# Four graph layers in sixteen groups: the loop over the groups written out, and a new order of the parts on five engines

## The chip, the core and the metric

The kernel runs on one core of a Trainium2 chip. A core has five engines that run their own instruction streams in order: PE (TensorE, matrix products), DVE (VectorE), ACT (ScalarE), POOL (GpSimd) and SP (SyncE, which here only issues DMAs). They meet through semaphores. The metric is the device time in microseconds of one launch, the median of several runs.

## What is computed

The input is x with 64 graphs of 128 nodes and 256 features, and one matrix adj of 128 x 128. Four graph layers follow each other, each with a residual and a layer norm behind it, all in float32. Cut to what matters:

```
def _L0(x):  return (adj @ x) @ weight + bias
def _L1(x):  h = x @ W
             e = leaky_relu(h @ a1 + (h @ a2).T) * adj
             return elu(softmax(e) @ h + beta * h)
def _L2(x):  q, k, v = x @ w_qkv            # 8 heads of 32
             o = softmax(where(adj == 0, -inf, q @ k.T * scale)) @ v
             o = o @ w_proj + b_proj
             return o + layernorm(o) * gamma + beta
def _L3(h):  # three steps
             a = adj @ h
             z = sigmoid(a @ w3 + h @ u3 + b);  r = sigmoid(a @ w4 + h @ u3 + b)
             hv = tanh(a @ w5 + (r * h) @ u5 + b)
             h = (1 - z) * h + z * hv
for layer in (_L0, _L1, _L2, _L3):  x = layernorm(x + layer(x))
```

## The kernel before

The 64 graphs are worked in 16 groups of 4 (G = 4, NG = 16). Of a group all that lies between the layers stays in SBUF; x is loaded and the result stored once by SP. Products with weights are made in float32r as three products each: an operand is split into a part `_hi` (a copy by ACT) and the rest `_lo` (a subtraction by DVE), and helper `three` (L258 to L260) issues lo*hi, hi*lo and hi*hi. So nearly every product is followed by the same chain: PE writes PSUM, ACT copies to `_hi`, DVE makes `_lo`, PE goes on.

The work of a group is cut into parts, and each part has a function on its engine. The first letter of a part's name tells the stage:

- c: layers 0 and 1. `c_y` is adj @ x (L959), `c_yhi` (ACT) and `c_ylo` (DVE, L733) split it, `c_out0` multiplies by w0, `c_xb` (POOL, L422) puts bias to x into x1, `c_x1sum` adds the product to x1, `c_x1t` turns it, `c_h`, `c_s2`, `c_et`, `c_hp` are the products of layer 1.
- m: layer 2. `m_x2t` turns x2 into PSUM MP, `m_k`, `m_v`, `m_q`, `m_score`, `m_turn`, `m_mix`, `m_proj` are its products, `m_pnorm` (POOL, L440) scales the probabilities, `m_x2b` (POOL, L433) prepares a residual, `m_norm1` (DVE, L842) writes x3 and signals m_done, `m_keep` (POOL, L459) copies x3 to x3_kept for the last residual, `m_x3t` (PE, L953) turns x3, `m_ht` and `m_h0hi` (ACT, L572, L578) take it from MP.
- g: layer 3, six half steps numbered 0 to 5 (three steps by two blocks of features). Of half step n, `g_a.n` is adj @ h, `g_hu.n`, `g_r.n`, `g_z.n`, `g_v.n` and `g_u5.n` are six matrix instructions each, `g_rsum`, `g_rh`, `g_rlo` (DVE) and `g_rtanh`, `g_rhi` (ACT) make r * h for `g_u5`, `g_update.n` is three DVE instructions (L888, L891, L894) that make the new h, and `g_turn.n` turns it. `g_res`, `g_stats` (DVE), `g_rstd` (POOL) and `g_norm` (ACT) are the last residual and norm.

Nothing is scheduled when the kernel runs. Five strings at the head (TENSOR_ORDER, SCALAR_ORDER, VECTOR_ORDER, POOL_ORDER, SYNC_ORDER) list the parts of one iteration in order, and since each engine works its stream in order, these tables set everything. An entry `c_y.0+3` in iteration g means: part c_y, half 0, of group g + 3. So an iteration holds the last part of group g and earlier layers of groups g + 1, g + 2 and g + 3; the layers of up to four groups are interleaved. Parts whose group is outside 0 to 15 are left out. Function `run` issues the iterations: -4 to 0 written out, 1 to 11 as one loop on each engine (`iterate` is the engine's `Fori`, with g in a register), 12 to 15 written out.

Waits that matter below: `m_x3t` waits for m_done (both halves of `m_norm1`), and so does `m_keep`, which from group 1 on also waits for res_done of the group before (`g_res` reads x3_kept). `m_x2t` waits for `m_h0hi` of the group before, since both use MP. `c_out0` waits for both `c_ylo`. `g_turn.n` waits for `g_update.n`. `g_u5` waits for both `g_rlo` of its step.

## Time and profile before

| | us |
|---|---|
| median of three runs | 1582.06 |
| lowest and highest | 1580.98, 1585.13 |
| span of the profiled execution | 1581.0 (the lowest run) |
| PE busy | 1438.1 |
| DVE busy | 1300.8 |
| ACT busy | 1047.0 |
| POOL busy | 600.8 |

The views used are the page (busy time of the engines over the whole span), windows (busy time in stretches of the span), waits (who sat idle until whom, and for how long), the timeline (instructions with their start and length, and in brackets the idle time of the engine just ahead and who ended it), and single lines of the kernel with shortest, median and longest duration. A line number is that of the kernel before. "issue" as the one waited for means that the engine waited for nothing that the profile shows. PE, DVE, ACT and POOL are in order, so that a long instruction or wait holds all behind it.

### The profile page before, as it was taken

What the parts mean: (1) busy time and instruction counts of PE and PEld (TensorE: products, weight loads), DVE (VectorE), ACT (ScalarE), POOL (GpSimd) and SP (SyncE); (2) the same over time, 40 slices, a digit from 0 to 9 for tenths busy, and PEclk for the clock granted to TensorE, in tenths of its full rate; (3) what the DMA queues carried; (4) which work ended last, traced back from release to release, by engine and by line L of the source; (5) the groups of instructions that cost most, each with busy time, mean ns of one, the idle gap of its engine ahead of it and who ended that gap; (6) DMA issues with size and microseconds to landing.
All of it is one profiled execution on the core that took longest, in us unless ns stands there. A gap on an engine that the chain in (4) does not pass through costs nothing.

```text
span 1581.0 us, 28631 instructions
## 1 busy us (share of the span) xinstructions
PE 1438.1 (91%) x8768; PEld 1191.4 (75%) x8768; DVE 1300.8 (82%) x3824; ACT 1047.0 (66%) x2716; POOL 600.8 (38%) x843
## 2 busy tenths in 40 slices
...
DMA packets 41257, 39.23 MB, mean 25 GB/s; under 512 B 3776, under 2 KB 41152, under 8 KB 41152
## 3 DMA queue, kind: packets, MB, share of 16 engines
...
## 4 chain that ended last, share of the span: by engine, by line
PE 41%; DVE 32%; issue 13%; ACT 11%; POOL 1%; DVEq 0%; DMA 0%; ACTq 0%; SPq 0%; POOLq 0%
PE MP L258 4%; DVE r_lo L876 4%; PE MP L260 4%; PE MP L259 4%; DVE x L842 3%; PE GP L258 3%; PE GP L959 3%; ACT p L545 3%; PE GP L260 3%; PE GP L259 3%; DVE p L803 3%; PE GQ L258 3%; PE GQ L259 2%; PE GQ L260 2%; DVE rt L870 2%
## 5 line engine op out<-in xcount | busy, mean ns | idle before, releaser
L440 POOL TENSOR_TENSOR p<-p,prd 128x512 f32<-128x512 f32 x128 | 163.5, 1292 | 307.2 <-DVE prd L813 307.2
L545 ACT ACTIVATE p<-p,pnm 128x128 f32<-128x128 f32 x512 | 199.2, 395 | 33.2 <-DVE pnm L807 32.8
L258 PE MATMUL GP<-a_lo,w_hi 128*128 128x512 f32 x384 | 156.3, 407 | 0.0
L260 PE MATMUL GP<-a_hi,w_hi 128*128 128x512 f32 x384 | 151.9, 396 | 0.0
L259 PE MATMUL GP<-a_hi,w_lo 128*128 128x512 f32 x384 | 151.8, 395 | 0.0
L803 DVE CUSTOM_DVE_ANT_0 p<-MP,mask 128x128 f32<-128x128 f32 x512 | 117.8, 285 | 15.6 <-issue 15.6
L389 POOL TENSOR_TENSOR gln_ve<-gln_mv,eps 128x4 f32<-128x4 f32 x16 | 3.2, 203 | 330.9 <-DVE gln_mv L714 330.9
L545 ACT ACTIVATION_READ_ACCUMULATOR p<-p,pnm 128x1 f32 x512 | 98.5, 192 | 0.0
L605 ACT ACTIVATE zt<-zt,bias_z 128x512 f32<-128x512 f32 x96 | 68.9, 717 | 43.6 <-DVE zt L881 43.2
L258 PE MATMUL CP<-w_lo,c_hi 128*128 128x256 f32 (+1 forms) x256 | 77.9, 304 | 19.3 <-DVE c_lo L733 17.8
L860 DVE TENSOR_TENSOR rt<-GP,hu 128x512 f32<-128x512 f32 x96 | 66.3, 690 | 35.3 <-PE GP L260 33.6
L590 ACT ACTIVATE hu<-GQ 128x512 f32<-128x512 f32 x96 | 55.4, 591 | 55.2 <-PE GQ L260 55.2
L876 DVE TENSOR_TENSOR r_lo<-rt,r_hi 128x512 fp32r<-128x512 f32 x96 | 87.3, 922 | 2.7 <-ACT r_hi L600 2.3
L870 DVE SCALAR_TENSOR_TENSOR rt<-rt,ht 128x512 f32<-128x512 f32 x96 | 89.2, 941 | 0.4 <-ACT rt L595 0.4
L258 PE MATMUL GP<-r_lo,u_hi 128*128 128x512 f32 x192 | 78.9, 411 | 11.1 <-DVE r_lo L876 11.0
L612 ACT ACTIVATE hv<-GP,bias_v 128x512 f32<-128x512 f32 x96 | 65.3, 680 | 32.0 <-PE GP L260 31.2
L595 ACT ACTIVATE rt<-rt,bias_r 128x512 f32<-128x512 f32 x96 | 68.6, 714 | 25.3 <-DVE rt L860 25.3
L260 PEld LDWEIGHTS GP<-a_hi,w_hi 128*128 128x128 f32 x384 | 72.1, 188 | 17.0
L259 PEld LDWEIGHTS GP<-a_hi,w_lo 128*128 128x128 f32 x384 | 72.2, 188 | 16.3
L258 PEld LDWEIGHTS GP<-a_lo,w_hi 128*128 128x128 f32 x384 | 72.2, 188 | 16.2 <-DVE a_lo L854 0.4
L258 PE MATMUL GQ<-h_lo,u_hi 128*128 128x512 f32 x192 | 79.4, 413 | 2.3 <-DVE hv L906 1.8
L854 DVE TENSOR_TENSOR a_lo<-GP,a_hi 128x512 fp32r<-128x512 f32 x96 | 64.5, 686 | 20.3 <-ACT a_hi L585 20.2
...
## 6 DMA issues: line engine op xcount, KB each, us to landing
kd_both<-k_both SPq DMA_DIRECT2D x128, 128.0 KB, 2.6
...
```

The source lines that it names most:

```text
L258: pe.matmul(dst, lhs[0], rhs[1], start=start, stop=False)
L259: pe.matmul(dst, lhs[1], rhs[0], start=False, stop=False)
L260: return pe.matmul(dst, lhs[0], rhs[0], start=False, stop=stop)
L440: pool.tensor_tensor(p, p, prd[b % 2][:, block_heads(k_)].unsqueeze(2).to_broadcast((128, HB, N)), ALU.mult).then_inc(sc_norm, 1)
L545: last = act.activation(p[:, h_, :], p[:, h_, :], ACT.Exp, bias=pnm[b % 2][:, h_:h_ + 1], scale=SCALE, accum_out=pden[b % 2][:, h_:h_ + 1])
L595: act.activation(rt[:, k_, :, :], rt[:, k_, :, :], ACT.Tanh, bias=bias_r[:, k_:k_ + 1], scale=0.5).then_inc(r_tanh, 1)
L605: act.activation(zt[:, k_, :, :], zt[:, k_, :, :], ACT.Tanh, bias=bias_z[:, k_:k_ + 1], scale=0.5).then_inc(z_tanh, 1)
L612: act.activation(hv[:, k_, :, :], feat(GP)[:, k_, :, :], ACT.Tanh, bias=bias_v[:, k_:k_ + 1]).then_inc(hv_tanh, 1)
L803: last = dve.tensor_tensor_reduce(p[:, h_, :], heads(MP)[:, h_, :], mask[:, :], 1.0, LOWEST, ALU.add, ALU.max, pmax[b % 2][:, h_:h_ + 1])
L860: dve.tensor_tensor(rt[:, k_, :, :], feat(GP)[:, k_, :, :], hu[:, k_, :, :], ALU.add).then_inc(r_sum, 1)
L870: dve.scalar_tensor_tensor(out=rt[:, k_, :, :], in0=rt[:, k_, :, :], scalar=1.0, in1=before(n)[:, k_, :, :], op0=ALU.add, op1=ALU.mult).th ...
L876: dve.tensor_tensor(rlo[:, k_, :, :], rt[:, k_, :, :], rhi[:, k_, :, :], ALU.subtract).then_inc(rh_lo, 1)
```

## The change

Two edits. First, `run` no longer makes a loop: iterations 1 to 11 are also written out, on all engines. That takes three lines out of the kernel, so that lines behind it stand three lower. The same parts are issued as before.

Second, all five tables are new. They hold the same parts for the same groups, in another order and cut at another point of the cycle (hence the other numbers behind the plus signs). The layer 0 parts `c_y`, `c_yhi` and `c_ylo` of the next group now stand in the last gate step of a group, and the ScalarE and VectorE tables give them four groups ahead.

```diff
 TENSOR_ORDER = """
-    c_y.0+3 m_x3t+1 g_a.0+1 g_a.1+1 m_x2t.0+2 m_x2t.1+2 c_y.1+3 g_turn.4+0 g_turn.5+0 m_k.0+2 m_k.1+2
...
+    g_hu.5+0 g_r.5+0 g_z.4+0 g_z.5+0 g_v.4+0 g_v.5+0 g_u5.4+0 g_u5.5+0 c_out0.0+3 m_x3t+1 g_a.0+1 g_a.1+1
+    g_turn.4+0 m_x2t.0+2 m_x2t.1+2 c_out0.1+3 g_turn.5+0 m_k.0+2 m_k.1+2 g_hu.0+1 m_v.0+2 m_v.1+2 m_q.0+2
...
 POOL_ORDER = """
-    c_xb+3 g_rstd+0 m_x2b+2 m_keep+1 c_rstd.0+3 c_rstd.1+3 m_pnorm.0+2 m_pnorm.1+2 m_pnorm.2+2 m_pnorm.3+2
...
+    m_rstd.3+1 m_keep+1 c_xb+3 m_x2b+2 c_rstd.0+3 g_rstd+0 c_rstd.1+3 m_pnorm.0+2
 """
-SYNC_ORDER = "c_load+4 m_spread.0+2 g_store+0 m_spread.1+2"
+SYNC_ORDER = "m_spread.1+2 c_load+4 m_spread.0+3 g_store+1"
...
             for g in range(-most, 1):
                 iteration(g)
-            with iterate(1, NG - most) as g:
-                iteration(g)
-            for g in range(NG - most, NG):
+            for g in range(1, NG):
                 iteration(g)
```

**PE, where x3 of a group is done.** The rows before start with the end of `g_u5.5`; CP<-adjt_s,xin is `c_y.0`, MP<-ident,x `m_x3t`, GP<-adjt_s,x `g_a.0` and `g_a.1`, the next MP<-ident,x `m_x2t`, then `c_y.1`, GQ<-ident,ht `g_turn.4` and `.5`, and MP<-f_lo,wk_hi the start of `m_k.0`.

```order
L260 MATMUL GP<-r_hi,u_hi 128x512
L959 MATMUL CP<-adjt_s,xin 128x128 x4
L953 MATMUL MP<-ident,x 128x128 x8
L959 MATMUL GP<-adjt_s,x 128x128 x8
L953 MATMUL MP<-ident,x 128x128 x8
L959 MATMUL CP<-adjt_s,xin 128x128 x4
L1130 MATMUL GQ<-ident,ht 128x128 x8
L258 MATMUL MP<-f_lo,wk_hi 128x512
```

In the change the same place is this, from the end of `c_out0.0` to the start of `c_out0.1` (CP<-w_lo,c_hi):

```order
L257 MATMUL CP<-w_lo,c_hi 128x256
L258 MATMUL CP<-w_hi,c_lo 128x256
L259 MATMUL CP<-w_hi,c_hi 128x256
L950 MATMUL MP<-ident,x 128x128 x8
L956 MATMUL GP<-adjt_s,x 128x128 x8
L1127 MATMUL GQ<-ident,ht 128x128 x4
L950 MATMUL MP<-ident,x 128x128 x8
L257 MATMUL CP<-w_lo,c_hi 128x256
```

`c_out0.0` stands ahead of `m_x3t` where `c_y.0` stood, `g_turn.4` stands between `g_a.1` and `m_x2t`, and `c_out0.1` between `m_x2t` and `g_turn.5`. The whole `c_y` is further up, ahead of `g_hu.4`.

**POOL, the same place.** The first row is the end of `m_rstd.3`; x<-xin,b_s is `c_xb`, the four gln rows `g_rstd`, x2b<-x,lbeta_s `m_x2b` and x_kept<-x,one `m_keep`.

```order
L395 TENSOR_TENSOR mln_mr<-mln_nm,mln_rs 128x2
L422 TENSOR_TENSOR x<-xin,b_s 128x1024
L389 TENSOR_TENSOR gln_ve<-gln_mv,eps 128x4
L390 TENSOR_TENSOR gln_nm<-gln_mv,minus_one 128x4
L392 TENSOR_TENSOR gln_rs<-gln_ve,minus_half 128x4
L395 TENSOR_TENSOR gln_mr<-gln_nm,gln_rs 128x4
L433 TENSOR_TENSOR x2b<-x,lbeta_s 128x1024
L459 TENSOR_TENSOR x_kept<-x,one 128x1024
```

And in the change:

```order
L392 TENSOR_TENSOR mln_mr<-mln_nm,mln_rs 128x2
L456 TENSOR_TENSOR x_kept<-x,one 128x1024
L419 TENSOR_TENSOR x<-xin,b_s 128x1024
L430 TENSOR_TENSOR x2b<-x,lbeta_s 128x1024
L386 TENSOR_TENSOR cln_ve<-cln_mv,eps 128x2
L387 TENSOR_TENSOR cln_nm<-cln_mv,minus_one 128x2
L389 TENSOR_TENSOR cln_rs<-cln_ve,minus_half 128x2
L392 TENSOR_TENSOR cln_mr<-cln_nm,cln_rs 128x2
L386 TENSOR_TENSOR gln_ve<-gln_mv,eps 128x4
L387 TENSOR_TENSOR gln_nm<-gln_mv,minus_one 128x4
L389 TENSOR_TENSOR gln_rs<-gln_ve,minus_half 128x4
L392 TENSOR_TENSOR gln_mr<-gln_nm,gln_rs 128x4
```

`m_keep` comes first and `c_xb` behind it; `c_rstd.0` (the cln rows) and then `g_rstd` follow `m_x2b`.

**ACT, ahead of the first gate step.** hu<-GQ is `g_hucopy`, f_hi<-MP `m_qhi`, hv<-hv,gln_mr,gln_rs `g_norm`, p,pden<-p,pnm `m_exp`, rt<-rt,bias_r `g_rtanh`, x<-x,cln_mr,cln_rs `c_norm0`.

```order
L538 ACTIVATE f_hi<-MP 128x512 x2
L590 ACTIVATE hu<-GQ 128x512
L473 ACTIVATE hv<-hv,gln_mr,gln_rs 128x256 x4
L545 ACTIVATE p,pden<-p,pnm 128x128 x4
L595 ACTIVATE rt<-rt,bias_r 128x512
L473 ACTIVATE x<-x,cln_mr,cln_rs 128x256 x2
```

And in the change:

```order
L587 ACTIVATE hu<-GQ 128x512
L535 ACTIVATE f_hi<-MP 128x512 x2
L470 ACTIVATE x<-x,cln_mr,cln_rs 128x256 x2
L470 ACTIVATE hv<-hv,gln_mr,gln_rs 128x256 x4
L592 ACTIVATE rt<-rt,bias_r 128x512
L587 ACTIVATE hu<-GQ 128x512
L597 ACTIVATE r_hi<-rt 128x512
```

`g_norm` still stands ahead of `g_rtanh.0`, now directly; `m_exp.0` is behind it and `c_norm0.0` ahead of both.

## Rows read from the trace of the kernel before

**Rows 1.** The page: its head, and busy time of the engines.

```profile
span 1581.0 us, 28631 instructions
...
PE 1438.1 (91%) x8768; PEld 1191.4 (75%) x8768; DVE 1300.8 (82%) x3824; ACT 1047.0 (66%) x2716; POOL 600.8 (38%) x843
```

**Rows 2.** Windows: stretch, length, busy us of engines (instructions), PE clock, DMA share.

```profile
0.00:127.72 127.72, 68.74 (x384) 57.16 (x384) 71.27 (x252) 54.97 (x162) 47.47 (x78) 0.77 0.20 57
...
220.43:310.81 90.38, 87.77 (x548) 73.38 (x548) 79.91 (x239) 64.67 (x169) 37.73 (x52) 1.00 0.10 24
...
310.81:401.05 90.24, 87.86 (x548) 73.42 (x548) 80.07 (x238) 64.77 (x169) 37.87 (x52) 1.00 0.10 25
...
401.05:494.31 93.26, 88.40 (x548) 73.23 (x548) 81.17 (x238) 64.73 (x169) 37.63 (x52) 1.00 0.09 23
...
1240.70:1333.90 93.20, 88.40 (x548) 73.24 (x548) 81.13 (x238) 64.71 (x169) 37.78 (x52) 1.00 0.09 23
...
1333.90:1422.07 88.17, 86.97 (x540) 72.38 (x540) 77.73 (x239) 63.45 (x167) 35.19 (x51) 1.00 0.08 19
...
1502.20:1581.00 78.80, 56.42 (x269) 44.32 (x268) 45.48 (x81) 34.44 (x56) 4.87 (x9) 0.91 0.04 14
```

**Rows 3.** Waits of PE in two periods: us in total, times, longest us.

```profile
PE MP L953 <- DVE x L842: 2.4, 2, 1.2
PE MP L953 <- ACT h_hi L578: 0.7, 2, 0.3
PE MP L1058 <- DVE k_both L818: 0.6, 2, 0.4
PE MP L258 <- DVE k_both L818: 0.6, 2, 0.3
PE GP L258 <- DVE r_lo L876: 0.2, 1, 0.2
```

**Rows 4.** Waits of DVE over the whole span.

```profile
DVE c_lo L733 <- issue: 46.2, 10, 4.7
```

**Rows 5.** Timeline of DVE: start, us, line, operation [idle before <- for whom].

```profile
323.76 1.29 DVE L733 TENSOR_TENSOR c_lo<-CP,c_hi 128x512 fp32r<-128x512 f32 x2 [1.42 <-ACT c_hi L480]
...
883.65 1.29 DVE L733 TENSOR_TENSOR c_lo<-CP,c_hi 128x512 fp32r<-128x512 f32 x2 [4.59 <-issue]
```

**Rows 6.** Timeline of DVE: x3 of three groups.

```profile
122.97 4.75 DVE L842 TENSOR_SCALAR x<-on,mln_rs,mln_mr 128x256 f32<-128x256 f32 x2 [1.01 <-POOL mln_mr L395]
...
863.95 3.49 DVE L842 TENSOR_SCALAR x<-on,mln_rs,mln_mr 128x256 f32<-128x256 f32 x4
...
1420.69 1.38 DVE L842 TENSOR_SCALAR x<-on,mln_rs,mln_mr 128x256 f32<-128x256 f32 x4
```

**Rows 7.** Timeline of POOL: its three long products of one period.

```profile
864.61 2.36 POOL L422 TENSOR_TENSOR x<-xin,b_s 128x1024 f32<-128x1024 f32 x1 [0.19 <-issue]
...
888.34 2.40 POOL L433 TENSOR_TENSOR x2b<-x,lbeta_s 128x1024 f32<-128x1024 f32 x1
...
890.70 1.89 POOL L459 TENSOR_TENSOR x_kept<-x,one 128x1024 f32<-128x1024 f32 x1
```

**Rows 8.** Timeline of PE: m_x3t and m_x2t at two boundaries.

```profile
127.77 1.97 PE L953 MATMUL MP<-ident,x 128*128 128x128 f32 x8 [16.43 <-DVE x L842]
...
867.50 1.10 PE L953 MATMUL MP<-ident,x 128*128 128x128 f32 x8 [1.29 <-DVE x L842]
...
870.71 1.06 PE L953 MATMUL MP<-ident,x 128*128 128x128 f32 x8 [0.33 <-ACT h_hi L578]
```

**Rows 9.** Two lines of DVE over the span: duration ns min/median/max.

```profile
L842 DVE TENSOR_SCALAR x<-on,mln_rs,mln_mr x64: 398/408/2536, 121.2 to 1501.8; 128x256 f32<-128x256 f32 x64
...
L891 DVE SCALAR_TENSOR_TENSOR hv<-zt,hv x96: 692/692/694, 166.1 to 1568.5; 128x512 f32<-128x512 f32 x96
```

**Rows 10.** Timeline of DVE and of PE in a last gate step.

```profile
948.84 0.69 DVE L860 TENSOR_TENSOR rt<-GP,hu 128x512 f32<-128x512 f32 x1 [0.33 <-PE GP L260]
...
958.43 1.05 PE L959 MATMUL CP<-adjt_s,xin 128*128 128x128 f32 x8
```

More of the change, by code:

```diff
@@ L40 @@
 TENSOR_ORDER = """
-    c_y.0+3 m_x3t+1 g_a.0+1 g_a.1+1 m_x2t.0+2 m_x2t.1+2 c_y.1+3 g_turn.4+0 g_turn.5+0 m_k.0+2 m_k.1+2
-    g_hu.0+1 m_v.0+2 m_v.1+2 m_q.0+2 m_q.1+2 c_out0.0+3 g_hu.1+1 g_r.0+1 m_score.0+2 c_out0.1+3
-    m_score.1+2 g_r.1+1 g_z.0+1 m_score.2+2 g_v.0+1 g_z.1+1 m_score.3+2 c_x1t.0+3 c_x1t.1+3 g_v.1+1
-    g_u5.0+1 g_u5.1+1 m_turn.0+2 m_turn.1+2 c_h.0+3 c_h.1+3 g_turn.0+1 m_mix.0+2 c_h.2+3 g_a.2+1
-    g_turn.1+1 m_score.4+2 c_h.3+3 m_score.5+2 g_hu.2+1 g_a.3+1 m_turn.2+2 c_s2+3 g_hu.3+1 m_turn.3+2
@@ L46 @@
-    g_r.2+1 g_r.3+1 m_mix.1+2 g_z.2+1 m_score.6+2 c_et+3 m_score.7+2 g_v.2+1 c_hp.0+3 g_v.3+1 g_u5.2+1
-    m_turn.4+2 m_turn.5+2 g_z.3+1 m_mix.2+2 g_u5.3+1 g_turn.2+1 m_turn.6+2 m_turn.7+2 c_hp.1+3 m_mix.3+2
-    g_a.4+1 m_proj.0+2 g_turn.3+1 m_proj.1+2 g_a.5+1 g_hu.4+1 g_hu.5+1 g_r.4+1 g_r.5+1 g_v.4+1 g_z.4+1
-    g_z.5+1 g_v.5+1 g_u5.4+1 g_u5.5+1
+    m_q.1+1 g_hu.1+0 g_r.0+0 m_score.0+1 g_r.1+0 m_score.1+1 g_z.0+0 m_score.2+1 g_v.0+0 g_z.1+0 g_u5.0+0
+    c_x1t.0+2 c_x1t.1+2 g_v.1+0 m_score.3+1 g_u5.1+0 g_turn.0+0 m_turn.0+1 c_h.0+2 m_turn.1+1 c_h.1+2
@@ new lines @@
+    g_a.2+0 m_mix.0+1 c_h.2+2 g_turn.1+0 m_score.4+1 c_h.3+2 m_score.5+1 g_a.3+0 g_hu.2+0 c_s2+2 m_turn.2+1
+    m_turn.3+1 g_r.2+0 g_hu.3+0 g_r.3+0 m_mix.1+1 g_z.2+0 m_score.6+1 m_score.7+1 g_v.2+0 g_u5.2+0
+    m_turn.4+1 c_et+2 m_turn.5+1 g_z.3+0 c_hp.0+2 m_mix.2+1 c_hp.1+2 g_v.3+0 g_u5.3+0 m_turn.6+1 m_turn.7+1
+    g_turn.2+0 m_mix.3+1 g_a.4+0 g_turn.3+0 m_proj.0+1 g_a.5+0 m_proj.1+1 c_y.0+3 c_y.1+3 g_hu.4+0 g_r.4+0
+    g_hu.5+0 g_r.5+0 g_z.4+0 g_z.5+0 g_v.4+0 g_v.5+0 g_u5.4+0 g_u5.5+0 c_out0.0+3 m_x3t+1 g_a.0+1 g_a.1+1
@@ L63 @@
+    m_ohi.3+2 g_hhi.2+1 g_hhi.3+1 c_eluexp.1+3 g_hncopy.3+1 g_ahi.4+1 g_ahi.5+1 m_norm0.0+2 c_yhi.0+4
+    g_hucopy.4+1 c_yhi.1+4 c_norm1.0+3 g_rtanh.4+1 g_hucopy.5+1 m_norm0.1+2 g_rtanh.5+1 g_rhi.4+1 g_rhi.5+1
+    g_vtanh.4+1 g_ztanh.4+1 c_norm1.1+3 g_ztanh.5+1
 """
 VECTOR_ORDER = """
-    c_ylo.0+3 c_ylo.1+3 g_stats+0 m_qlo.0+2 m_qlo.1+2 c_x1sum.0+3 c_stats.0+3 m_max.0+2 g_rsum.0+1
-    c_x1sum.1+3 c_stats.1+3 m_max.1+2 g_rsum.1+1 g_zsum.0+1 g_rh.0+1 m_max.2+2 g_rh.1+1 m_prd.0+2
-    m_prd.1+2 g_rlo.0+1 g_rlo.1+1 m_max.3+2 c_x1lo.0+3 g_zsum.1+1 c_x1lo.1+3 g_update.0+1 g_update.1+1
```

40 lines of the change are left out of this document (20 added, 20 removed).

## Prediction, made before the change was run

> **What bounds the kernel now.** I read the page first, then the windows, then who waits for whom. The page says that TensorE is busy for 1438 of 1581 us [rows 1]; vector work follows with 1301. I cut the span where x3 of a group is finished (the end of the four L842 instructions); from there the next group's gate steps can start. I call that moment the boundary of a group, and the stretch between two of them a period. There are 16 boundaries: the first at 127.72, the last at 1502.20. The windows [rows 2] give three kinds of period. Two straight-written ones take 90.38 and 90.24 us. The ten from 401.05 to 1333.90, in which the written loop jumps back, take 932.85 us, 93.29 each. The last full one, straight again, takes 88.17. Fill (127.72) and drain (78.80) stand outside.
>
> TensorE sets the period: in the two straight periods all its idle time for a named engine is 4.5 us, 2.25 a period [rows 3]: 1.2 for x (L842), 0.35 for h_hi, two of 0.3 for k_both, 0.1 for r_lo. The other 88 us are matmuls and their changes of form. So no order can bring a period far below 88.0.
>
> **The loop is removed.** At each jump VectorE stands still for 4.6 us with nothing to wait for: 46.2 us in 10 times [rows 4]. In the timeline it is the 4.59 us ahead of c_lo (L733) at 883.65; at the same place in the straight period the engine waits 1.42 us, for ScalarE [rows 5]. TensorE needs that c_lo for c_out0.0, and the stall then travels on to r_lo. The price of all jumps and register instructions, on all engines, is the difference of the periods and not the stall: 93.29 - 90.24 = 3.05 us, ten times, **30.4 us**. The other side of the trade would be that streaming straight code costs something. The periods of 90.38 and 88.17 us are straight code with the same number of matmuls (548 and 540), and show no such loss, so I add nothing.
>
> The Trainium skill ("Runtime: NRT & Kernel Launch", Instruction fetch mechanics) says that a taken branch outside the fetched pages forces a fetch, while sequential code streams nearly hidden. By that rule the whole difference goes as well; the trace agrees, with the 4.59 us above and its absence in the straight periods.
>
> **The boundary.** What moves there: m_keep goes ahead of c_xb on POOL, c_y.1 and c_out0.0 go ahead of m_x3t on PE, c_yhi and c_ylo go into the last gate step, g_turn.4 comes right behind g_a.1.
> Before, c_xb (L422, 2.36 us) starts at 864.61 in the midst of L842 (863.95, four instructions, 3.49 us) [rows 6, 7]. One of the 64 L842 took 2.54 us against a median of 0.41 [rows 9]: it sat until POOL was done. At the boundary of 1422.07 there is no c_xb left to do, and the four take 1.38 us [rows 6]. So L842 loses 2.1 us at 13 boundaries, and m_x3t waits 1.29 us for it [rows 8]. In the change, POOL stands in m_keep, which needs m_done, until L842 is over, so the collision is gone.
> Is L842 in time then? VectorE enters the last step when the first r product is done, at 948.84, and m_x3t is free to go at 959.4 (c_y.0 starts at 958.43 and lasts 0.9) [rows 10]. L842 ended at 960.71, 11.9 us after 948.84. Now it is 11.9 - 2.1 + 1.2 (two c_ylo put in) = 11.0. PE has in that stretch one part more behind the first r (g_hu.5, 1.4 us) and c_out0.0 (1.4) in place of c_y.0 (0.9): 10.6 + 1.9 = 12.5. So x is 1.5 us early, and the 1.2 us wait goes at 13 boundaries: **15.6 us**. As a cross-check, the 88.17 us period lacks c_y.0 (0.9) and the wait (1.2): 88.2 + 0.9 = 89.1 = 90.3 - 1.2.
> What is late next is h_new for g_turn.4. Its three vector instructions need 2.1 us from L842's end, PE needs 0.9 + 1.9 us for m_x3t and g_a to get there, and x is early: no wait. g_turn.4 (0.45 us) covers the 0.35 us for h_hi ahead of m_x2t.
> The vector work displaced: each c_ylo (2 x 0.6) still lies in time in which VectorE waits elsewhere; it is busy for 80 of 90 us [rows 2].
>
> **The small waits.** The h_hi wait and the two for k_both make 0.95 us a period [rows 3]. m_turn.6 now has c_hp.1 and g_v.3 (2.4 us) more ahead of it, m_proj.0 has g_turn.3 (0.45); all three should go. New waits can come, and no row prices them. Two places are thin. g_u5.0 has lost 2.3 us of cover (c_x1t, g_v.1 and m_score.3 now stand behind it, m_score.1 is new under it), while the vector chain up to g_rlo.1 is shorter by a similar amount (m_max.2, m_prd and g_zsum stand behind it, so the products of m_pnorm no longer meet it); I count 0.2 us of slack. c_hp.0 waits for c_etcopy, which stands behind m_exp.6; I count 0.4 us late. From below it is zero. From above the nearest wait is the 1.29 us of [rows 8]; I take 0.55 a period, near the small waits of [rows 3]. Net 0.4 us in 14 periods: **5.6 us**, between 0.95 x 14 = 13 and (0.95 - 1.5) x 14 = -8.
>
> **The fill.** The first boundary has the same collision, worse: two L842 took 4.75 us, where two free ones take 0.7, since c_xb and m_x2b both ran. That is **4.0 us**. PE waits 16.43 us there [rows 8]; c_y.1 and c_out0.0 (0.9 + 1.4) of a later group now lie in that wait: **2.3 us**. The drain is one group's chain; its parts are the same, I leave it at 78.8.
>
> **Sum.** 1581.0 (the profiled execution; its span is its time, 1580.98, the lowest of three runs with median 1582.06) - 30.4 - 15.6 - 5.6 - 6.3 = 1523.1. The median stands 1.1 us above: **1524 us**.
>
> **Rivals.**
> A, the forecast: 1512 to 1536.
> B, all small waits go without new ones, and restarts behind them too: another 0.55 x 14 = 8 us and some: 1500 to 1512. For it: VectorE gains some 3 us of blocked time a period. Against it: 88 us is hard ground.
> C, new waits eat the order's gain. Place: g_u5.0 or c_hp.0, at 1.5 us a period: 1524 + 0.95 x 14 = 1537, up to 1556. For it: ScalarE and VectorE queues are in order and thin there.
> D, the change doesn't do what it says: straight code of sixteen groups stalls the fetch now and then, at 4.59 us each. If each period had half of one, 1524 + 32 = 1556. Against it: the straight periods of before.
> E, slower. In the change g_norm stands ahead of g_rtanh.0 on ScalarE, and waits for g_rstd, which stands on POOL behind m_keep, c_xb, m_x2b and c_rstd.0. m_keep waits for the g_res of the group before (res_done), which comes 8 us behind the boundary; from there 1.9 + 2.4 + 2.4 us [rows 7] and two small norms of 1.3 and 1.6 us lie ahead of g_norm, 17.9 in all, and g_rtanh.0 could start at 20. Its input (g_r.0, then g_rsum.0) I count at 19 to 20 from the parts ahead of it. Each us more that POOL is late goes through r to g_u5.0 and to PE. It decides from (1587 - 1524) / 14 = 4.5 us a period: then 1587 and more. Against it: POOL's long products meet only vector instructions that read PSUM or one SBUF tile.
> F: m_keep, c_xb and m_x2b start right at the boundary and meet g_update.4 and .5. These (L888, L891, L894) took 0.69 us at most in 96 times [rows 9], and no row has them beside a long POOL product. Were each blocked as L842 was, h_new.5 would be 5.9 us late and PE would lose about 4: 1524 + 4 x 13 = 1576. Against it: the res_done wait keeps POOL 8 us away.
> The Trainium skill ("SBUF — State Buffer", Who interferes with whom) states that a VectorE instruction with two SBUF inputs is blocked for the whole of a GpSimd one that reads SBUF. By that rule the updates would pay just this if F's order of events came; for L842 the trace agrees, 2.54 us against 0.41.
>
> **Chances.** A 0.55, B 0.12, C 0.17, D 0.05, E 0.05, F 0.03, no difference for a reason that I do not see 0.03. The range 1500 to 1552 takes A, B and most of C, 0.82. Faster by over 0.3% (what a measurement of this kernel can tell from no change): A to D and F, 0.92; within it 0.03; slower 0.05.
>
> **What would show it.** Loop: no wait of VectorE on "issue" ahead of c_lo, all middle periods alike. Boundary: every L842 near 0.41 us, no PE wait on it; POOL's m_keep starts some 8 us behind it. Small waits: PE idle time for named engines under 1.9 us a period, periods of 88.0 to 89.2. E would show as ScalarE waiting ahead of g_norm and PE ahead of g_u5.0 for r_lo; D as "issue" waits in straight code. What would make me wrong most easily is a thin chain in the middle of the period that I did not walk.

## The result, and the profile after

The changed kernel takes 1495.05 us (median of four runs, 1493.11 to 1496.48), the kernel before 1583.6 beside it. The ratio is 0.943, with an interval of 0.940 to 0.945. The forecast was 1524, with a range from 1500 to 1552: right in direction, 29 us too high, and the result lies under the range. Lines stand three lower than before: L839 is what L842 was.

The page and the windows of the changed kernel, cut at the end of the L839 instructions as those of before [rows 2] were at L842:

```profile
span 1494.6 us, 27313 instructions
...
PE 1411.4 (94%) x8768; PEld 1194.3 (80%) x8768; DVE 1227.9 (82%) x3824; ACT 1037.6 (69%) x2716; POOL 567.2 (38%) x843
```

```profile
0.00:123.74 123.74, 72.14 (x404) 60.03 (x404) 71.13 (x254) 55.88 (x164) 41.93 (x76) 0.81 0.21 59
209.95:296.73 86.78, 86.34 (x550) 73.70 (x549) 75.57 (x239) 64.19 (x170) 35.48 (x52) 1.00 0.10 25
817.46:904.22 86.76, 86.32 (x550) 73.69 (x549) 75.60 (x239) 64.17 (x170) 35.51 (x52) 1.00 0.10 26
1251.23:1337.56 86.33, 84.42 (x527) 70.75 (x525) 74.43 (x237) 63.57 (x169) 35.19 (x52) 1.00 0.08 20
1416.08:1494.60 78.52, 57.23 (x269) 44.18 (x268) 45.58 (x82) 33.86 (x56) 4.89 (x9) 0.91 0.04 14
```

Where the 86.4 us between the two profiled executions went: the fill fell by 4.0 (127.72 to 123.74), the first period by 6.5 (92.71 to 86.21), the thirteen periods behind it by 74.0 (1201.64 to 1127.61), the last period by 1.6, the drain by 0.3. Of the 74.0 I had forecast 30.4 for the loop and about 21 for the order. A period is now 86.76 us, under the 88 which I had called hard ground.

Timelines of the changed kernel (start, length, engine, operation, idle time ahead) at two boundaries, VectorE first, GpSimd behind:

```profile
123.00 0.74 DVE L839 TENSOR_SCALAR x<-on,mln_rs,mln_mr 128x256 f32<-128x256 f32 x2 [1.17 <-POOL mln_mr L392]
...
903.16 1.06 DVE L839 TENSOR_SCALAR x<-on,mln_rs,mln_mr 128x256 f32<-128x256 f32 x3
```

```profile
913.04 1.90 POOL L456 TENSOR_TENSOR x_kept<-x,one 128x1024 f32<-128x1024 f32 x1 [9.74 <-DVE hv L903]
914.89 2.40 POOL L419 TENSOR_TENSOR x<-xin,b_s 128x1024 f32<-128x1024 f32 x1
917.25 2.39 POOL L430 TENSOR_TENSOR x2b<-x,lbeta_s 128x1024 f32<-128x1024 f32 x1
```

The collision of [rows 6] and [rows 7] is gone, and the copy product waits 9.74 us for the last residual (L903) and starts 8.8 us behind the boundary at 904.22. The first pair takes 0.74 us where it took 4.75.

TensorE at the boundary, and all that it waits for by name in nine periods (300 to 1100 us) of the changed kernel:

```profile
904.82 1.04 PE L950 MATMUL MP<-ident,x 128*128 128x128 f32 x8
905.69 1.95 PE L956 MATMUL GP<-adjt_s,x 128*128 128x128 f32 x16
907.48 0.60 PE L1127 MATMUL GQ<-ident,ht 128*128 128x128 f32 x4
907.98 1.06 PE L950 MATMUL MP<-ident,x 128*128 128x128 f32 x8
```

```profile
PE MP L1063 <- ACT pt L551: 4.0, 9, 0.4
```

No bracket is left at m_x3t and m_x2t [rows 8]. One wait is left in a period, 0.45 us ahead of the fourth m_mix.

### The profile page after: what moved, and what is told of

It is laid out like the page before. It is cut to its first block, busy times and chain, and to the rows that moved or that the text cites. A ratio compares the mean times of both kernels' runs of the same rounds, so it can differ in the third digit from the quotient of the medians.

```text
span 1494.6 us, 27313 instructions
## 1 busy us (share of the span) xinstructions
PE 1411.4 (94%) x8768; PEld 1194.3 (80%) x8768; DVE 1227.9 (82%) x3824; ACT 1037.6 (69%) x2716; POOL 567.2 (38%) x843
## 4 chain that ended last, share of the span: by engine, by line
PE 86%; DVE 6%; ACT 4%; issue 2%; DMA 1%; POOL 1%; SPq 0%; ACTq 0%; DVEq 0%; POOLq 0%
PE GP L257 8%; PE GP L258 8%; PE GP L259 8%; PE MP L257 6%; PE MP L259 6%; PE MP L258 6%; PE GQ L257 6%; PE GQ L258 6%; PE GQ L259 6%; PE GP L956 5%; PE MP L1055 3%; PE MP L1063 2%; PE CP L257 2%; PE GQ L1127 2%; PE CP L1006 2%
## 5 line engine op out<-in xcount | busy, mean ns | idle before, releaser
L437 POOL TENSOR_TENSOR p<-p,prd 128x512 f32<-128x512 f32 x128 | 133.3, 1042 | 363.1 <-DVE prd L810 363.1
L609 ACT ACTIVATE hv<-GP,bias_v 128x512 f32<-128x512 f32 x96 | 65.3, 680 | 86.5 <-PE GP L259 86.4
L386 POOL TENSOR_TENSOR cln_ve<-cln_mv,eps 128x2 f32<-128x2 f32 x64 | 26.8, 419 | 200.2 <-DVE cln_mv L711 200.2
L257 PE MATMUL CP<-w_lo,c_hi 128*128 128x256 f32 (+1 forms) x256 | 81.2, 317 | 17.6 <-DVE c_lo L730 16.2
L885 DVE TENSOR_TENSOR hv<-hv,ht 128x512 f32<-128x512 f32 x96 | 66.2, 689 | 31.1 <-ACT hv L609 31.1
L867 DVE SCALAR_TENSOR_TENSOR rt<-rt,ht 128x512 f32<-128x512 f32 x96 | 69.2, 721 | 24.9 <-ACT rt L592 24.9
L456 POOL TENSOR_TENSOR x_kept<-x,one 128x1024 f32<-128x1024 f32 x16 | 30.3, 1897 | 144.2 <-DVE hv L903 143.3
L257 PE MATMUL GQ<-a_lo,w_hi 128*128 128x512 f32 x192 | 78.9, 411 | 0.3 <-ACT hu L587 0.3
L888 DVE SCALAR_TENSOR_TENSOR hv<-zt,hv 128x512 f32<-128x512 f32 x96 | 66.5, 693 | 15.0 <-ACT zt L602 6.1
L597 ACT ACTIVATE r_hi<-rt 128x512 fp32r<-128x512 f32 x96 | 60.3, 628 | 26.5 <-DVE rt L867 26.5
```

What stands on the lines that cost most here:

```text
L257: pe.matmul(dst, lhs[0], rhs[1], start=start, stop=False)
L437: pool.tensor_tensor(p, p, prd[b % 2][:, block_heads(k_)].unsqueeze(2).to_broadcast((128, HB, N)), ALU.mult).then_inc(sc_norm, 1)
L609: act.activation(hv[:, k_, :, :], feat(GP)[:, k_, :, :], ACT.Tanh, bias=bias_v[:, k_:k_ + 1]).then_inc(hv_tanh, 1)
L867: dve.scalar_tensor_tensor(out=rt[:, k_, :, :], in0=rt[:, k_, :, :], scalar=1.0, in1=before(n)[:, k_, :, :], op0=ALU.add, op1=ALU.mult).th ...
L885: dve.tensor_tensor(v_, v_, h_, ALU.subtract).then_inc(hv_diff, 1)
L888: dve.scalar_tensor_tensor(out=v_, in0=zt[:, k_, :, :], scalar=1.0, in1=v_, op0=ALU.add, op1=ALU.mult).then_inc(hv_scaled, 1)
```

## The experiments

They were measured in four sets, each beside the kernel before, whose median was 1584.4, 1586.6, 1584.1 and 1585.1 us; a ratio is to the kernel before in its own set. A difference of a few us between runs of different sets is no finding by itself. "Straight" below means written out.

### 1. The loop alone, the tables alone

```diff
-            with iterate(1, NG - most) as g:
-                iteration(g)
-            for g in range(NG - most, NG):
+            for g in range(1, NG):
                 iteration(g)
```

The old tables with this edit alone:

> The tables of before, only the loop written out. The price of the jumps was taken as the difference of the periods: 3.05 us ten times, so a span of 1581.0 - 30.4 = 1550.6, all middle periods alike at 90.24 and no wait of VectorE on issue ahead of c_lo. If straight code stalled the fetch (rival D), the periods would be uneven and the span above 1556. If the jumps had been cheap and the order did all, the span would stay near 1581.

Measured 1554.7 us, ratio 0.982 (0.979 to 0.984). The steady periods are 90.10 us and no wait on "issue" is left ahead of c_lo. TensorE's waits in nine of them (300 to 1100 us), on which the step-by-step account below rests:

```profile
PE MP L953 <- DVE x L842: 11.0, 9, 1.2
PE MP L953 <- ACT h_hi L578: 3.0, 9, 0.3
PE MP L1058 <- DVE k_both L818: 2.9, 8, 0.4
PE MP L258 <- DVE k_both L818: 2.2, 8, 0.3
```

From the second to the fifteenth boundary it takes 1169.8 us, 31.8 less than before, and the medians of the set differ by 29.7: the forecast's loop term of 30.4, confirmed for the old tables.

The new tables with the loop kept (the reverse of that edit in the changed kernel):

> The five new tables, with the loop kept. If the two edits add up, 1494.6 + 30.4 = 1525. Rival: the jump of VectorE now falls behind g_rsum.0, into the r chain that feeds g_u5.0; its 4.6 us would reach PE nearly whole: 86.8 + 4 = 91 us a period in the ten periods with a jump, 1494.6 + 42 = 1537. If the jump is hidden at its new place, 1495 to 1505.

Measured 1497.85 us, ratio 0.946 (0.944 to 0.949): the third case. Periods are 86.98 us, and keeping the loop costs 3 us in all. So the two edits don't add up, and the question became why a loop that costs 30 us in one program is free in the other. The timeline of VectorE in this kernel, whose loop jumps back between these two parts:

```profile
925.07 0.69 DVE L859 TENSOR_TENSOR rt<-GP,hu 128x512 f32<-128x512 f32 x1 [0.88 <-PE GP L259]
925.78 0.29 DVE L802 CUSTOM_DVE_ANT_0 p<-MP,mask 128x128 f32<-128x128 f32 x1
```

No stop at all. The DMA view tells the two apart. Its rows give the queue, packets, MB and share of the engines. A looped period of the kernel before (401.05 to 494.31):

```profile
q1 hardware_dynamic: 2208, 2.10, 8.8%
q14 instruction: 5, 0.04, 0.1%
```

The same view of the run above, 818.45 to 905.41:

```profile
q1 hardware_dynamic: 2208, 2.10, 9.5%
```

The second queue has nothing. Five packets of 8 KB are fetched again in each period of the kernel before, three of them around the stop: they start at 878.95, 881.92 and 884.31, and VectorE stands still from 879.06 to 883.65. How many instructions a packet holds follows from straight code: the changed kernel moves 71 packets of 16 KB on one instruction queue and 71 of 8 KB on the other, its trace has 18179 instructions of TensorE and 9134 of all other engines, and that makes 256 and 129 for a packet. So I take 128 for one of 8 KB. Both loops are as long (316 and 317 VectorE instructions in the compiled stream); they only lie elsewhere.

### 2. The same loop, moved in its code

```diff
+            for n in range(24):
+                dve.memset(filler[:, n:n + 1], 0.0)
             rest(0, WEIGHTS[0:1])
```

> The kernel before, tables and loop untouched, with 24 one-column memsets of a tile that nobody reads put ahead of VectorE's first subtraction. They cost under 2 us once, in a stretch where VectorE waits for the first loads; all they do is to shift where VectorE's loop lies in its code, by 24 instructions. Why look: in the profile of the kernel before, a steady period moves 5 packets of 8 KB on an instruction queue (128 instructions each), three of them within 879 to 886 us, where VectorE stands still for 4.59 us; with the new tables and the loop kept there is none in any steady period, and no such stop. Both loops hold nearly as many VectorE instructions (283 and 286), but they begin 21 and end 24 instructions apart. Theory P (the place of the code in its 128-instruction pieces decides): the packets and the 4.59 us stops go, the period falls from 93.27 to about 90.1 (that of the old tables written out), ten times, so 1584 - 30 = 1554, between 1550 and 1560. Rival O (what stands beside the jump in the order decides: in the old tables it comes where VectorE has no slack): packets and stops stay, 1582 to 1587.

Measured 1553.6 us, ratio 0.981 (0.977 to 0.984), against 1554.7 for the straight version. The period is 90.33, and the DMA view of it (400.10 to 490.41) shows no instruction queue. Twenty-four memsets that nobody needs are worth the whole of my loop term. The next two tried rules on the new tables:

> The new tables with the loop kept (1497.9 us), with 104 one-column memsets ahead of VectorE's first subtraction: with them VectorE's loop begins and ends in its 128-instruction pieces where that of the kernel before does (within 3 instructions). They take about 7 us once, in the fill, of which VectorE waits at least some; up to 5 us of the result may be that. Theory P: 5 instruction packets in each steady period again, and a stop of VectorE of 3 to 5 us at the jump, which now stands between a rt sum (L859) and the first row maxima (L802), some 20 us behind the boundary; TensorE is behind it by some 2 us of slack in the scores and 0.5 us at r_lo, so a period grows by 2 to 4 us, ten times: 1518 to 1540. Rival O (the place in the order hides the jump): no packets, or packets and no stop that TensorE feels: 1498 to 1503.

Measured 1486.6 us, ratio 0.937 (0.935 to 0.940), outside both expectations: no packets, and faster than the changed kernel itself (that is section 5).

> The new tables with the loop kept (1497.9 us), with 235 one-column memsets ahead of VectorE's first subtraction into a tile laid out behind all others, so that no tile moves. With the four runs with a loop so far one rule fits on the place of VectorE's loop: it refetches in each period where the loop touches three blocks of 256 instructions (counted with some 25 to 40 instructions that stand ahead of the kernel's own), and not where it lies in two. The kernel before begins its loop at VectorE instruction 725 and ends it at 1008 (213 and 240 within a block of 256), refetching; the same shifted by 24 (749 to 1032), the new tables (746 to 1032) and these shifted by 104 (850 to 1136) don't. Here it is 981 to 1267, or 213 to 243 within a block. Theory P (the block rule): 5 instruction packets of 8 KB in each steady period, a stop of VectorE of 4 us or so at the jump, between the rt sum and the first row maxima, and TensorE loses 2 to 4 us of it in each of 11 periods: 1520 to 1542; up to 10 us of fill on top, as the memsets take 14 us of VectorE ahead of its first work. Rival O (in the new order the jump costs nothing wherever the code lies): steady periods of 87.0, 1498 and up to 10 us of fill.

Measured 1497.7 us, ratio 0.945 (0.943 to 0.947), periods 86.98, no packets: the rule with blocks of 256 instructions, so counted, fell. The positions in it were too low, since some instructions of the kernel are two of the stream. With positions from the compiled stream, where the loop of the kernel before runs from 841 to 1157, two more:

> The kernel before, tables and loop untouched, with 128 one-column memsets ahead of VectorE's first subtraction, into a tile laid out behind all others (no tile moves). In the compiled VectorE stream the loop then runs from instruction 969 to 1285; in the kernel before it is 841 to 1157 (five packets of 8 KB and a stop of 4.6 us in each period), with 24 memsets 865 to 1181 (none). If what counts is where the loop lies within pieces of 128 instructions (8 KB, the size of the packets), the packets and the stop are here as before: period 93.27, 1584 and up to 7 us of fill. If it is where it lies within blocks of 256, or in the whole stream, they may be gone: period 90.33, 1554 and up to 7.

Measured 1586.2 us, ratio 1.0005 (0.999 to 1.002): five packets a period, 46.1 us on "issue", periods of 93.27, as before.

> The new tables with the loop kept (1497.9 us) and 230 one-column memsets (into a tile behind all others, no tile moves) ahead of VectorE's first subtraction. In the compiled VectorE stream the loop runs from 1097 to 1414: modulo 128 and modulo 256 that is 73 to 6 and 73 to 134, against 73 to 5 and 73 to 133 in the kernel before, closer than the run with 235 memsets (1102 to 1419, no packets). If the place within 128 or 256 instructions alone sets it, the packets come back, and then the run tells what the stop costs under the new order: VectorE stops some 4 us between the rt sum and the first row maxima, TensorE has 0.5 to 2 us of slack to it: 2 to 4 us more in each of 11 periods, 1520 to 1542. If not (no packets), 1495 to 1499, and where the stop comes from beyond 'the loop's place in the old program' stays open.

Measured 1550.4 us, ratio 0.978 (0.975 to 0.980). The packets are back (843.85 to 935.74):

```profile
q1 hardware_dynamic: 2208, 2.10, 9.2%
q14 instruction: 5, 0.04, 0.1%
```

VectorE's timeline at the jump, between the same two parts as above (the memset belongs to the row maxima), and what TensorE waits for over the span (total, times, longest):

```profile
863.48 0.69 DVE L862 TENSOR_TENSOR rt<-GP,hu 128x512 f32<-128x512 f32 x1 [0.88 <-PE GP L260]
869.51 0.06 DVE L707 MEMSET unused<- 128x1 f32 x1 [5.33 <-issue]
```

```profile
PE MP L258 <- DVE pmax L805: 29.4, 11, 2.9
...
PE GP L258 <- DVE r_lo L878: 11.1, 8, 1.5
```

VectorE stands for 5.33 us, and TensorE passes most of it on: 2.9 us for the row maxima (their read frees MP), 1.5 for r_lo. Periods are 91.87 or 92.9 us, 4.9 to 5.9 more than without the packets, and the run is 52.6 us slower than with the loop 230 instructions earlier. My 2 to 4 us were too low.

The seven looped placements, by where the loop starts and ends within 128 instructions of the VectorE stream:

| run | start, end | packets in a period | us |
|---|---|---|---|
| before | 73, 5 | 5 | 1582 to 1587 (medians) |
| old tables, +128 | 73, 5 | 5 | 1586.2 |
| new tables, +230 | 73, 6 | 5 | 1550.4 |
| new tables, +104 | 75, 8 | 0 | 1486.6 |
| new tables, +235 | 78, 11 | 0 | 1497.7 |
| old tables, +24 | 97, 29 | 0 | 1553.6 |
| new tables | 99, 32 | 0 | 1497.9 |

What is shown: the place of the loop decides, a shift by 128 instructions changes nothing, and the switch lies between 73 and 75 at the start or 6 and 8 at the end. That the pattern repeats at a fraction of 128 already is not excluded by these seven places. Whether the start or the end counts, and why a loop that reaches a little further into its last piece escapes, is not shown. The Trainium skill ("Runtime: NRT & Kernel Launch", Instruction fetch mechanics) says that only a branch to a target outside the two fetched pages must wait for a fetch. The runs agree that a taken branch can be free; the 16 KB (256 instructions) that it gives for a page fit the packets of TensorE's queue, but not the 8 KB packets here, nor the stop that stays after a shift of 128 instructions; for VectorE the measurement decides.

So for a well placed loop the straight code is worth nothing (1553.6 against 1554.7) to 3 us (1497.85 to 1495.05), for a badly placed one 30 us under the old order and 55 under the new (1550.4 to 1495.05). At equal bad placement the tables alone bring 1585.1 to 1550.4.

### 3. The boundary

The changed kernel with c_xb ahead of m_keep again:

```diff
-    m_rstd.3+1 m_keep+1 c_xb+3 m_x2b+2 ...
+    m_rstd.3+1 c_xb+3 m_keep+1 m_x2b+2 ...
```

> The changed kernel with c_xb put back ahead of m_keep on POOL, so that it meets the x3 norm again. Collision theory: one of the four norm instructions takes 2.5 us again, x3 comes 2.1 us later. In the changed kernel x3 is done 0.6 us before PE begins m_x3t, so PE waits 1.5 us at 13 boundaries: 1494.6 + 20 = 1515. By the 1.5 us of slack that the prediction worked out it would be 0.6 us, 1502. If the collision is no cause, 1495.

Measured 1519.6 us, ratio 0.960 (0.958 to 0.962). Periods are 88.33, and the wait of the forecast is back:

```profile
PE MP L950 <- DVE x L839: 22.1, 15, 3.3
```

The four L839 at a boundary take 3.44 us again, as before, where the changed kernel has 1.38. One swap of two GpSimd parts costs 24.5 us. It also sizes the slack: the products lose 2.1 us and the period grows by 1.57, so x3 was 0.5 to 0.6 us early, not 1.5.

The reverse from the other side: the old tables, straight, with m_keep ahead of c_xb.

```diff
-    c_xb+3 g_rstd+0 m_x2b+2 m_keep+1 c_rstd.0+3 ...
+    m_keep+1 c_xb+3 g_rstd+0 m_x2b+2 c_rstd.0+3 ...
```

> The kernel before with its loop written out (1554.7 us) and one thing more: on GpSimd the copy product m_keep moved ahead of the zeroing of xb, so that the copy product is over or beside other work when VectorE writes x3 at the boundary. Prediction's own reading (each wait is worth the idle row in front of TensorE): 1.2 us at each of 13 straight boundaries, 1554.7 - 15.6 = 1539. Rival, the pitch reading (a wait is worth what is missing in the distance from one TensorE start to the next, 1.39 us here, as modelled ends lie over the next start): 1554.7 - 18 to 20 = 1535 to 1537; a little more where the four x3 products fall from 3.4 to 1.4 us and free VectorE ahead of the updates. If 1.2 and 1.39 can't be told apart by the time, the gaps of the trace tell it: period 88.9 or 88.6. A third: the collision only moves to h's product or the updates, as with two copies of x3_kept: then no gain or a loss, 1554 or more.

Measured 1533.65 us, ratio 0.966 (0.963 to 0.970): 21 us for one word moved. Of these 4.0 are the collision in the fill, which goes too (the last two L842 of the first group from 4.75 to 0.74 us) and was a term by itself in the forecast. The fourteen periods from the first boundary on lose 17.3 us in the profiled executions, which is what stands against the 15.6. The period falls by 1.45, from 90.10 in the straight run to 88.65, though the listed waits on x were 1.2 us each; 88.6 was what the reading by distances of starts had forecast.

What if nothing holds the copy product back at the boundary? The changed kernel with two x3_kept in turn:

```diff
-                if later(g):
-                    pool.wait_ge(res_done, g)
-                pool.tensor_tensor(x3_kept[:, :, :], x3[:, :, :], ...
+                if g > 1:
+                    pool.wait_ge(res_done, g - 1)
+                pool.tensor_tensor(x3_kept[g % 2][:, :, :], x3[:, :, :], ...
```

> The changed kernel with two copies of x3_kept in turn, so that m_keep need not wait for the last residual sum of the group before. m_keep, c_xb and m_x2b then start right at the boundary and stand beside g_update.4 and g_update.5, whose instructions have two SBUF inputs. Rival F of the prediction (the updates are blocked as the norm was): h_new.5 up to 5.9 us late, PE loses about 4 us a period, 1494.6 + 52 = 1547, and the longest L888 in the thousands of ns instead of 694. If such instructions are not blocked: L888 at 690 ns and 1495.

Measured 1570.25 us, ratio 0.992 (0.990 to 0.995): 75 us slower than with one buffer. Periods are 91.5 and 93.1 in turn. TensorE's waits, one of the update's instructions (shortest, median, longest), and a boundary on VectorE and GpSimd:

```profile
PE GQ L1127 <- DVE ht L891: 52.2, 33, 2.8
```

```profile
L885 DVE TENSOR_TENSOR hv<-hv,ht x96: 678/692/2872, 149.0 to 1555.1; 128x512 f32<-128x512 f32 x96
```

```profile
852.19 2.27 POOL L456 TENSOR_TENSOR x_kept<-x,one 128x1024 f32<-128x1024 f32 x1 [0.99 <-DVE x L839]
```

```profile
852.82 2.20 DVE L888 SCALAR_TENSOR_TENSOR hv<-zt,hv 128x512 f32<-128x512 f32 x1
855.05 2.72 DVE L891 SCALAR_TENSOR_TENSOR ht<-hv,ht 128x512 f32<-128x512 f32 x1
```

L888 and L891 take 0.69 us when alone; here L888 ends 0.56 us behind the copy product (854.46) and L891 0.55 us behind c_xb, which runs from 854.43 to 857.22. Over the thirteen periods from the second boundary to the fifteenth the three lines of the update take 5.7 us more a period than in the changed kernel, no other VectorE line more than 0.02, and the period is 5.5 us longer. That is the mechanism of rival F, which the res_done wait keeps away, and it costs 4.8 or 6.3 us a period where I had said 4. The Trainium skill ("SBUF — State Buffer", Who interferes with whom) states that rule for a VectorE instruction with two SBUF inputs; this run agrees, 2.20 and 2.72 us against 0.69.

### 4. The small waits and the new ones

Three moves of the change's kind on top of the run with m_keep first:

```diff
-    ... g_a.1+1 m_x2t.0+2 m_x2t.1+2 c_y.1+3 g_turn.4+0 g_turn.5+0 ...
+    ... g_a.1+1 g_turn.4+0 m_x2t.0+2 m_x2t.1+2 c_y.1+3 g_turn.5+0 ...
-    ... m_mix.2+2 g_u5.3+1 g_turn.2+1 m_turn.6+2 m_turn.7+2 c_hp.1+3 m_mix.3+2
-    g_a.4+1 m_proj.0+2 g_turn.3+1 m_proj.1+2 ...
+    ... m_mix.2+2 c_hp.1+3 g_u5.3+1 g_turn.2+1 m_turn.6+2 m_turn.7+2 m_mix.3+2
+    g_a.4+1 g_turn.3+1 m_proj.0+2 m_proj.1+2 ...
```

> The kernel before with its loop written out and m_keep ahead of c_xb (1533.7 us, period 88.65), and three moves on TensorE of the kind that the change makes: h's transposes g_turn.4 ahead of m_x2t, c_hp.1 ahead of g_u5.3 (so ahead of m_turn.6) and g_turn.3 ahead of m_proj.0. They give cover to the waits before the x2 transposes (0.50 us by the distance of starts), m_turn.6 (0.53) and m_proj.0 (0.44); the idle rows of the three together show about 0.9. Theory S (small covers are worth what the distances show, and the modelled idle rows understate them): up to 1.4 us a period, less what moves behind: 87.3 to 87.7, so 1512 to 1520. Rival R (the idle rows are right): 0.9 us, 1520 to 1523. Rival N (they only move: h's products, u5.3's hv or the norm of el come too late for what follows): 1530 to 1545.

Measured 1528.2 us, ratio 0.965 (0.963 to 0.966), 5.4 us less and a period of 88.3: less than each of my cases for a gain. The two intervals overlap, so the gain rests on the periods: from the second boundary to the fifteenth they add up to 1148.9 us, 5.3 less than in the run that this one starts from. The waits of TensorE in nine periods (300 to 1100 us), first of the run that this one starts from, then of this one:

```profile
PE MP L1058 <- DVE k_both L818: 3.3, 9, 0.4
PE MP L953 <- ACT h_hi L578: 3.0, 9, 0.3
PE MP L258 <- DVE k_both L818: 2.5, 9, 0.3
PE MP L258 <- DMA kd_both<-k_both: 0.2, 1, 0.2
```

```profile
PE MP L1066 <- ACT pt L554: 7.3, 9, 0.8
PE MP L258 <- DVE f_lo L786: 2.2, 9, 0.2
```

All three waits went, and two others came of the same sum (9.0 and 9.5 us): the fourth mix lost the cover of c_hp.1, and m_k that of g_turn.4. A part moved ahead of one wait is taken from behind another. The new tables move the whole cycle, and they leave 4.0 us in those nine periods, all at the fourth mix.

Can that last one go too? The changed kernel with these moves, on TensorE and on ScalarE:

```diff
-    ... g_v.3+0 g_u5.3+0 m_turn.6+1 m_turn.7+1
+    ... g_v.3+0 m_turn.6+1 m_turn.7+1 g_u5.3+0
-    ... g_ztanh.3+1 g_vtanh.3+1 m_ptcopy.6+2 m_ptcopy.7+2 ...
+    ... g_ztanh.3+1 m_ptcopy.6+2 m_ptcopy.7+2 g_vtanh.3+1 ...
```

> The changed kernel with the one wait that its periods still show ahead of TensorE (0.45 us at the fourth mix, for the fourth pair of copied transposes) given cover: the transposes m_turn.6 and .7 ahead of g_u5.3 on TensorE, and their copies ahead of g_vtanh.3 on ScalarE. By the distances of TensorE's starts this wait is 0.61 us. Theory: it goes, and nothing takes its place: period 86.76 - 0.5 = 86.2, 14 times, 1495 - 7 to 9 = 1486 to 1488. Rival: hv of the fourth step comes 1.2 us later on ScalarE and the chain to the next h_lo and the first product of the next step is as tight, so the wait only moves: 1494 to 1497, or worse, up to 1505.

Measured 1505.9 us, ratio 0.950 (0.948 to 0.953): 10.9 us slower than the change. The wait at the mix is gone, and these stand in its place:

```profile
PE GQ L1127 <- DVE ht L891: 14.6, 21, 1.6
...
PE GP L956 <- ACT hn L619: 6.8, 19, 0.8
```

By the edit, the new h comes later by what the copies take, and its transposes and the next adj @ h wait.

Last, rival E's wait on GpSimd, measured by one more whole-tile sum behind m_x2b:

```diff
+                pool.tensor_tensor(spare[:, :, :], x2[:, :, :], lbeta_s..., ALU.add)
```

> The changed kernel with one more sum over a whole tile (2.4 us) on GpSimd behind m_x2b, into a tile that nobody reads, so everything that GpSimd does behind it, g_rstd among it, comes 2.4 us later. This measures what the prediction's rival on GpSimd's train rested on: that the norm of the last layer now stands on ScalarE ahead of g_rtanh.0. With its 4096 bytes the tiles behind x3_kept move, but by a whole 4096. Theory E (that wait is near the path): the norm starts 2.4 us later, r_lo.1 is done some 0.5 us ahead of the u5 products today, so TensorE loses 1.5 to 2 us in each of 14 periods: 1516 to 1523. Rival (GpSimd has more slack than its train shows): 1494 to 1497. The extra sum also holds a buffer port against VectorE for 2.4 us where four L839 or the f_lo products may stand: that alone would cost under 1 us a period, 1495 to 1509.

Measured 1518.5 us, ratio 0.958 (0.955 to 0.960), periods near 88.5. The norm now waits for GpSimd, and TensorE for r_lo:

```profile
939.93 2.08 ACT L472 ACTIVATE hv<-hv,gln_mr,gln_rs 128x256 f32<-128x256 f32 x4 [0.45 <-POOL gln_mr L393]
```

```profile
PE GP L258 <- DVE r_lo L875: 20.2, 15, 1.5
```

The extra sum held up no vector instruction beside it: VectorE's busy time in the periods is the same to 0.02 us a period. So rival E's chain is real, with about 0.6 us of slack (2.4 us later cost 1.76 a period). In the changed kernel it just holds.

### 5. An unused tile

The run with 104 memsets was 11 us faster than the same tables without them, with no packets in either. Its tile of 416 bytes had moved the last layer's tiles. The changed kernel with that tile alone, unread and unwritten:

```diff
         x3_kept = sb("x3_kept", [128, G, D])
+        filler = sb("filler", [128, 104])
```

> The changed kernel, its tables and its written-out loop untouched, with one tile of 416 bytes per partition, which nobody reads or writes, laid out in SBUF ahead of ht0: that moves ht, h, a, rt, zt, r, hv and hn, the tiles of the last layer, by 416 bytes. Why look: the run with the new tables, the loop and 104 memsets took 1486.6 us where I expected 1518 or 1498; it has no instruction packets in its steady periods, as the one without the memsets, but the distance between the starts of its 512-wide matmuls on a, r and h is 0.227 us where it was 0.232 to 0.237, and only the tiles that lie behind its filler changed. Theory L (where these tiles lie in SBUF sets what a matmul's stream costs): period 86.76 - 0.75 = 86.0, 1495 - 11 = 1484, between 1482 and 1487. Rival C (it is where VectorE's code or the other engines' code lies): no change, 1493 to 1497.

Measured 1484.6 us, ratio 0.937 (0.935 to 0.939): theory L. Then the tile ahead of xin, so that f, c, x and k move too:

> The changed kernel with the same unused 416 bytes laid out ahead of xin: every tile but the weights, identity and adjacency moves by 416 bytes, those of the last layer to where they are in the run with the tile ahead of ht0. Theory L1 (what counts is where the last layer's tiles lie against the weights): the same gain, 1484, and perhaps more where f and c come to lie as well as a, r and h. L2 (what counts is where the tiles of different layers lie against one another, since other engines read and write those while TensorE streams): no gain, 1493 to 1497. Rival C: 1493 to 1497 as well, but then the run with the tile ahead of ht0 shows no gain either.

Measured 1481.6 us, ratio 0.935 (0.933 to 0.937): L1, and the fastest of all kernels here, 13 us under the changed one. The starts show it. TensorE's timeline in the changed kernel, and the same matmuls in this one:

```profile
928.97 0.39 PE L257 MATMUL GP<-a_lo,w_hi 128*128 128x512 f32 x1
...
931.07 0.39 PE L257 MATMUL GP<-r_lo,u_hi 128*128 128x512 f32 x1
```

```profile
920.63 0.39 PE L258 MATMUL GP<-a_lo,w_hi 128*128 128x512 f32 x1
...
922.67 0.40 PE L258 MATMUL GP<-r_lo,u_hi 128*128 128x512 f32 x1
```

Nine matmuls later it is 2.10 us in the one and 2.04 in the other, 0.233 against 0.227 each, at the same granted clock of 1.00. A period has 228 such 512-wide matmuls, and is 0.98 us shorter (86.76 to 85.78). Over eight steady periods the mean distance between two of them is 0.2333 us in the changed kernel, 0.2300 with the tile ahead of ht0 and 0.2282 with it ahead of xin. A tile of 96 bytes at the first place, in the run with 24 memsets, left it at 0.2328 (0.2335 in the straight old tables), and the 4096 bytes of the second x3_kept at 0.2334, so that section 3 doesn't hang on this. Which property of the addresses counts was not found.

## Why the prediction was right and wrong, step by step

**Direction and mechanisms held.** No stop is left on "issue" ahead of c_lo; every L839 takes 0.38 to 0.42 us; POOL's copy starts 8.8 us behind the boundary, where 8 was said; the fill's collision was worth the 4.0 us to the tenth; the drain stayed (78.8 to 78.5).

**"No order can bring a period far below 88.0" failed, and most of the miss with it.** This step took the listed idle time of TensorE (2.25 us in a straight period) for all that an order can give. From the straight old order to the change the listed waits fell from 2.1 to 0.45 us, by 1.7, and the period by 3.34 (90.10 to 86.76). The ends of matmuls are modelled and lie over the start of the next, so part of a wait hides in them. The case of [rows 8] shows it: before the change the sixteen adjt_s matmuls start at 868.43 and m_x2t at 870.71, 2.28 us later; in the changed kernel, with no wait, sixteen of them take from 905.69 to 907.48, 1.79 us. So that wait cost 0.49 us where its row says 0.33. Taken by the distances of starts, the named waits of the old order in one period come to 1.4 for x, 0.5 ahead of m_x2t, 0.5 each ahead of m_turn.6 and m_proj.0 (k_both) and 0.15 for r_lo, 3.05 in all; the one that the change has at the fourth mix comes to 0.5. The rest, 0.8, lies in gaps of 0.1 to 0.3 us for which no row names anyone, such as 0.3 ahead of h's transposes; I have no run for them one by one. The forecast had 1.6 us a period for the order, the runs 3.34: over 14 periods that is 24 of the 29 us.

**The boundary term** was 15.6 us with 1.2 a period. Over the same fourteen periods it is 17.3 one way (straight old order, 1.45 in a steady period) and 21.8 the other (the changed kernel with c_xb first, 1.57); the 21 and 24.5 us of the launches hold more, the 21 the 4.0 of the fill among it. The mechanism was right; the size was read from the idle row. The slack of 1.5 us in its working was 0.5 to 0.6.

**The small waits** were set at 0.4 us net. With three of the moves alone they gave 0.37 a period, as the forecast had it, but for another reason: the waits moved. The full tables gave 1.5 us more a period (88.3 to 86.76). The new waits that I charged at g_u5.0 and c_hp.0 did not come; 0.2 us of slack at g_u5.0 was counted, 0.6 found. One came where I had not looked, at the fourth mix, 0.45 a period by its row, so that the 0.55 charged for new waits was about right by luck. What failed is the other half: the waits that went were worth more than the 0.95 of their rows.

**The loop term** of 30.4 us was right for the old tables (31.8 measured from the second boundary to the fifteenth), and wrong as to what it is a property of. I took the stop as the price of a jump. It was that of a loop that happened to lie badly in its code, and 24 instructions ahead of it would have done the same. That loop and order add up was never argued: under the new order the loop costs 2.8 us where it falls by itself, and would have cost 55 at the same bad place. That the number fits is luck of the starting point.

**The fill**: of 6.3 us the 4.0 came, the 2.3 for c_y.1 and c_out0 in the waiting time did not show at the first boundary. The first period fell by 6.5 us, 2.9 more than the next one did; whether these are the same 2.3 was not tested.

**The rivals.** B, under A, was the nearest: it let the small waits go with the restarts behind them, and should have held more than 0.12. It was bounded by the same 88 us. C's places did get thinner, and the run with the extra sum shows the price at one of them: 1.76 us a period ahead of the u5 products cost 23 us. The run with the covered mix shows a third thin place, at h's transposes, 11 us; c_hp.0 has no run. D did not come: the changed kernel moves 71 packets on each of its two instruction queues, and VectorE waits on "issue" twice in the whole span, 1.7 us in the fill and 0.3 later. E and F are real mechanisms that this order just avoids. In E the delay adds up to 17.6 us, not 17.9, and its argument that products with one SBUF tile are safe beside GpSimd was unsound: L842 reads one tile and two columns, and was the instruction held up. For the same reason L842 is a neighbour of the case of two SBUF inputs that was cited for F, and no instance of it; the run with two x3_kept is.
